# Running sums and routing on VectorE split and placed among the gated products, with one log table load moved forward

## The edit

In the scans of the running sums, a gated product of the shared expert is put between the two halves (k = 0 and k = 1) of each sum, and the products after them move up by one or two. The routing, done before in two blocks (after S0 and after S3), is cut in six: the top-4 search stands before S0, selection after S0, rank after S1, slots after S4, odds after S5 and shares after S6. TensorE's two count matmuls stand after four front products in place of three, and ScalarE's tanh of the odds after the second gate in place of the third. ScalarE gets a logarithm of a 128x1 constant into a scratch tile of its own, behind the turned columns of the next chunk. The norm and the products themselves are as before.

```diff
--- before.py
+++ after.py
@@ -162,6 +162,7 @@
         notfirst = sb("notfirst", [P, TT * E], F32)
         power = sb("power", [P, TT], F32)
         eps_c = sb("eps_c", [P, 1], F32)
+        log_one = sb("log_one", [P, 1], F32)
 
         filled = sb("filled", [P, E], F32)
         first_slot = sb("first_slot", [P, E], F32)
@@ -626,10 +627,10 @@
                     if turn.kind == "first":
                         pe.wait_ge(wlo_done, 3)
                     pe.wait_ge(*mid.at(turn, "ylo1"))
-                    front_up(0, 1, 2)
+                    front_up(0, 1, 2, 3)
                     if turn.shared:
                         counts()
-                    front_up(3, 4, 5, 6, 7)
+                    front_up(4, 5, 6, 7)
                 if turn.next:
 
                     pe.wait_ge(*norm1.at(turn, "b"))
@@ -789,7 +790,7 @@
                             upper([n + 3])
                     if turn.kind == "last":
                         upper_expert(n)
-                    if turn.front and turn.shared and n == 2:
+                    if turn.front and turn.shared and n == 1:
                         odds_tanh()
 
                 def odds_tanh():
@@ -849,6 +850,8 @@
                     turned(turn, "b")
                 if turn.next:
 
+                    nc.scalar.activation(log_one[:, :], eps_c[:, 0:1], ACT.Ln)
+
                     def take(part, to):
 
                         nc.scalar.copy(to[:, :, :], ring[:, slot_of(turn, part), :, :]).then_inc(*act_done.did(turn, part))
@@ -1005,7 +1008,7 @@
                 ins.then_inc(*routed.did(turn, event))
                 dve.wait_ge(*routed.at(turn, event))
 
-            def route_a(turn):
+            def route_top(turn):
 
                 dve.wait_ge(*logit_out.at(turn, "tanh"))
                 V.tensor_copy(lg[:, :, :], scr[:, 1, 0:TT * RW].rearrange("p (t r) -> p t r", t=TT)
@@ -1020,6 +1023,8 @@
                 fourth = top8[:, :, TOPK - 1:TOPK].to_broadcast([P, TT, E])
                 V.tensor_tensor(r3(GT), l, fourth, ALU.is_gt).then_inc(*routed.did(turn, "gt"))
                 link(turn, V.tensor_tensor(r3(EQ), l, fourth, ALU.is_equal), "eq")
+
+            def route_select(turn):
                 link(turn, V.tensor_reduce(rsm[:, 0, :], r3(GT), AX_X, ALU.add), "cgt")
                 link(turn, V.tensor_scalar(rsm[:, 1, :], rsm[:, 0, :], -1.0, float(TOPK), ALU.mult, ALU.add), "need")
                 link(turn, V.tensor_tensor_scan(rt[:, CEQ, :], notfirst[:, :], rt[:, EQ, :], 0.0, ALU.mult, ALU.add), "ceq")
@@ -1027,10 +1032,22 @@
                 link(turn, V.tensor_tensor(rt[:, TIE, :], rt[:, EQ, :], rt[:, OK, :], ALU.mult), "tie")
                 link(turn, V.tensor_tensor(rt[:, SEL, :], rt[:, GT, :], rt[:, TIE, :], ALU.add), "sel")
                 V.tensor_copy(selb[:, :], rt[:, SEL, :]).then_inc(*routed.did(turn, "selb"))
+
+            def route_rank(turn):
                 link(turn, V.tensor_tensor_scan(rt[:, RANK, :], notfirst[:, :], rt[:, SEL, :], 0.0, ALU.mult, ALU.add), "rank")
                 link(turn, V.tensor_tensor(rt[:, RSEL, :], rt[:, RANK, :], rt[:, SEL, :], ALU.mult), "rsel")
 
+            def route_a(turn):
+                route_top(turn)
+                route_select(turn)
+                route_rank(turn)
+
             def route_b(turn):
+                route_slots(turn)
+                route_odds(turn)
+                route_shares(turn)
+
+            def route_slots(turn):
 
                 dve.wait_ge(*scr_full.at(turn, "count"))
                 link(turn, V.tensor_copy(rt[:, OFF, 0:E], filled[:, :]), "off0")
@@ -1047,12 +1064,16 @@
                 dve.wait_ge(id_out, scattered({"steady": turn.t, "tail": CHUNKS - 2, "last": CHUNKS - 1}[turn.kind]))
                 V.tensor_copy(slot_u[:, :], slot_f[:, :, :].rearrange("p t k -> p (t k)")).then_inc(*routed.did(turn, "slotu"))
 
+            def route_odds(turn):
+
                 dve.wait_ge(*logit_out.at(turn, "odds"))
                 V.scalar_tensor_tensor(rt[:, NUM, :], odds[:, :], 1.0, rt[:, SEL, :], ALU.add, ALU.mult
                                        ).then_inc(*routed.did(turn, "num"))
                 link(turn, V.tensor_scalar(rt[:, DEN, :], odds[:, :], -1.0, 1.0, ALU.mult, ALU.add), "den")
                 link(turn, V.reciprocal(rt[:, DEN, :], rt[:, DEN, :]), "rec")
                 link(turn, V.tensor_tensor(rt[:, ODDS, :], rt[:, NUM, :], rt[:, DEN, :], ALU.mult), "odds")
+
+            def route_shares(turn):
                 shares = rt[:, ODDS, :].rearrange("p (t e) -> p t e", t=TT)
                 link(turn, V.tensor_reduce(total[:, 0, :], shares, AX_X, ALU.add), "all")
                 link(turn, V.reciprocal(total[:, 1, :], total[:, 0, :]), "inv")
@@ -1125,6 +1146,8 @@
                 note(V.scalar_tensor_tensor(packed[:, :], packed[:, :], 2.0, by4[:, :, 0], ALU.mult, ALU.add))
                 note(V.tensor_copy(others[:, :], packed[:, :]))
                 assert list_steps == LISTS_SET
+
+            ROUTING = [(route_select,), (route_rank,), (), (), (route_slots,), (route_odds,), (route_shares,)]
 
             def turn_(turn):
                 def shared_products(*tiles):
@@ -1154,30 +1177,31 @@
                     dve.wait_ge(*rms_done.at(turn, "w"))
                     V.tensor_tensor(vsb[:, :, :], vsb[:, :, :], ksb[:, :, :], ALU.mult).then_inc(*mid.did(turn, "wv"))
 
-                    def scans(to, of, end, name):
+                    def scans(to, of, end, name, between):
                         for k in range(KD):
                             for b in range(BATCH):
                                 i = V.tensor_tensor_scan(to[:, k, b * RUN:(b + 1) * RUN], ones_row[:, :],
                                                          of[:, k, b * RUN:(b + 1) * RUN], end[:, k, b:b + 1], ALU.mult, ALU.add)
+                            if k < KD - 1:
+                                shared_products(between)
                         i.then_inc(*mid.did(turn, name))
                         dve.wait_ge(*mid.at(turn, name))
                         V.tensor_copy(end[:, :, :], to[:, :, :].rearrange("p k (b r) -> p k b r", b=BATCH)[:, :, :, RUN - 1]
                                       ).then_inc(*mid.did(turn, name[:-3] + "end"))
                     if turn.kind != "first":
                         dve.wait_ge(*mid.before(turn, "kvend"))
-                    scans(wsum, ksb, wend, "wsum")
+                    scans(wsum, ksb, wend, "wsum", 0)
                     dve.wait_ge(*mid.at(turn, "wv"))
-                    shared_products(0)
-                    scans(kvsum, vsb, kvend, "kvsum")
-                    shared_products(1, 2)
+                    shared_products(1)
+                    scans(kvsum, vsb, kvend, "kvsum", 2)
+                    shared_products(3)
 
                     dve.wait_ge(*rms_done.at(turn, "eq"))
                     V.scalar_tensor_tensor(qsb[:, :, :], qsb[:, :, :], 1.0, wsum[:, :, :], ALU.add, ALU.mult
                                            ).then_inc(*mid.did(turn, "d"))
-                    shared_products(3)
+                    shared_products(4, 5)
                     dve.wait_ge(*mid.at(turn, "d"))
                     V.reciprocal(ksb[:, 0, :], qsb[:, 0, :]).then_inc(*mid.did(turn, "rec0"))
-                    shared_products(4, 5)
                     for k in range(KD):
                         if k:
                             V.reciprocal(ksb[:, k, :], qsb[:, k, :]).then_inc(*mid.did(turn, f"rec{k}"))
@@ -1200,13 +1224,14 @@
                         i.then_inc(*pair_done.did(turn, f"D{d}"))
                 if turn.front and turn.next:
                     first_norm(turn, 0)
+                if turn.front and turn.shared:
+                    route_top(turn)
                 if turn.front:
                     for f in range(FT):
                         product(turn, f"S{f}")
-                        if turn.shared and f == 0:
-                            route_a(turn)
-                        if turn.shared and f == 3:
-                            route_b(turn)
+                        if turn.shared and f < len(ROUTING):
+                            for part in ROUTING[f]:
+                                part(turn)
                         if turn.kind == "first" and f + 3 < len(PIECES):
                             lower_weights([f + 3])
                         if turn.next and f in (1, 2):
```

## The program it belongs to

```python
# attention part (x: 2 x 2048 x 256)
q, k, v = split(rms(layernorm(x)) @ w_qkv.T)
q, k = rms(q), rms(k)
w = exp(k)
y = sigmoid(q) * (cumsum(w * v) / (cumsum(w) + 1e-6))
u, g = split(y @ w_swiglu.T)            # 2 x 1024
x = x + layernorm(x) + (u * silu(g)) @ w_out.T
# feed-forward part, h = layernorm(x)
probs = softmax(h @ gate_w.T)           # 16 experts
top 4 of them, shared out to sum 1
shared = (silu(h @ Wg) * (h @ Wu)) @ Wd * sigmoid(h @ gate_vec)   # 704 wide
sparse = sum over the 4 experts of weight * expert(h)             # 176 wide
x = x + h + shared + sparse
```

## Where the time went without the edit

| | |
|---|---|
| median of 3 runs | 1100.91 us |
| the profiled execution's own time | 1092.88 us |
| its span | 1091.1 us |
| PE (TensorE) busy | 899.3 us, 82% |
| DVE (VectorE) busy | 738.9 us, 68% |
| ACT (ScalarE) busy | 485.2 us, 44% |
| POOL (GpSimd) busy | 609.0 us, 56% |
| mean granted TensorE clock | 0.933 of full |

### Its profile

How to read it: one execution, slowest core, us unless ns; L and a number is a source line. 1 busy time by engine, 2 the same in 40 slices (tenths; PEclk the granted TensorE clock), 3 DMA queues, 4 the chain that set the end, 5 groups by cost and what they waited for, 6 DMA issues and landing times.

```text
span 1091.1 us, 20747 instructions
## 1 busy us (share of the span) xinstructions
PE 899.3 (82%) x5352; PEld 795.7 (73%) x5353; DVE 738.9 (68%) x1893; ACT 485.2 (44%) x1007; POOL 609.0 (56%) x479
## 2 busy tenths in 40 slices
PE   3189989889889889889889896619999999999930
PEld 2068768768778778768778775519998989989920
DVE  4764874974975965965965854966776767767623
ACT  3454524525435435335335332345655655655510
POOL 4044337637548548538538455635776777767740
PEclk9689999999999999989989998859999999999965
DMA  7930012012012102102102105485777877778769
GB/s 291 332 128 18 3 39 85 22 38 87 19 38 87 35 22 87 47 10 87 48 10 87 36 20 208 166 294 110 130 137 124 133 126 131 133 126 132 116 138 365
DMA packets 78481, 115.79 MB, mean 106 GB/s; under 512 B 8784, under 2 KB 66256, under 8 KB 78064
## 3 DMA queue, kind: packets, MB, share of 16 engines
q1 hardware_dynamic: 50368, 73.28, 20.8%
q0 software_dynamic: 26928, 37.90, 19.4%
q10 hardware_dynamic: 1152, 4.19, 0.9%
HBM read 59.51 MB, written 65.27 MB: 114 GB/s over the span
## 4 chain that ended last, share of the span: by engine, by line
PE 32%; issue 29%; POOL 23%; DVE 7%; DMA 5%; ACT 2%; SPq 1%; DVEq 0%; POOLq 0%; ACTq 0%
PE ring L503 19%; POOL listed L1414 9%; POOL hid_lo L1359 9%; PE scr L503 5%; POOL res L1407 3%; PE ring L660 3%; DMA part<-sum_b 2%; PE ring L677 1%; PE scr L692 1%; PE scr L693 1%; DMA sum_a<-ysb,put_now 1%; PE ring L678 1%; SPq L492 1%; DMA wraw<-w 1%; DVE hid L991 1%
## 5 line engine op out<-in xcount | busy, mean ns | idle before, releaser
L1359 POOL TENSOR_TENSOR hid_lo<-hid,hid_hi 128x512 fp32r<-128x512 f32 x112 | 161.0, 1446 | 199.5 <-ACT hid_hi L762 199.1
L1426 POOL DMA_INDIRECT sum_a<-ysb,put_now x72 | 111.8, 1553 | 79.9 <-ACT ysb L888 56.4
L1414 POOL DMA_INDIRECT listed<-xrow,slot_u x128 | 132.8, 1037 | 37.2 <-issue 37.0
L503 PE MATMUL ring<-feat_hi,whi 128*128 128x512 f32 x288 | 119.1, 414 | 35.9 <-DVE hid L991 28.7
L503 PE MATMUL ring<-y_hi,whi 128*128 128x512 f32 x256 | 106.9, 418 | 50.5 <-DVE hid L991 25.8
L503 PE MATMUL ring<-whi,hid_hi 128*128 128x256 f32 x448 | 127.5, 285 | 1.9 <-POOL hid_lo L1359 1.9
L1426 POOL DMA_INDIRECT sum_b<-ysb,put_now x72 | 111.8, 1553 | 27.4 <-DMA sum_b<-ysb,put_now 13.8
L503 PE MATMUL ring<-wlo,hid_hi 128*128 128x256 f32 x448 | 126.7, 283 | 0.0
L503 PE MATMUL ring<-whi,hid_lo 128*128 128x256 f32 x448 | 126.7, 283 | 0.0
L769 ACT ACTIVATE gate<-ring 128x512 f32<-128x512 f32 x112 | 66.1, 597 | 119.4 <-PE ring L503 119.4
L762 ACT CAST hid_hi<-hid 128x512 fp32r<-128x512 f32 x112 | 69.0, 618 | 110.5 <-DVE hid L991 110.3
(11 more groups left out here) (204 smaller groups left out, 2336.7 us busy)
## 6 DMA issues: line engine op xcount, KB each, us to landing
xg<-listed SPq DMA_DIRECT2D x144, 144.0 KB
eraw<-w_rows SPq DMA_DIRECT2D x16, 608.0 KB, 9.2
w_rows<-w_up SPq DMA_DIRECT2D x1, 5632.0 KB, 22.6
xin<-x SPq DMA_DIRECT2D x8, 512.0 KB, 3.5
sum_b<-padrow SPq DMA_DIRECT2D x8, 512.0 KB, 3.8
sum_a<-x SPq DMA_DIRECT2D x8, 512.0 KB, 3.0
part<-sum_a SPq DMA_DIRECT2D x8, 512.0 KB, 12.5
part<-sum_b SPq DMA_DIRECT2D x8, 512.0 KB, 13.9
```

The source lines that it names most:

```text
L503: mm = pe.matmul(out, lhs[a], rhs[b], start=first and n == 0, stop=last and n == 2)
L1359: G.tensor_tensor(hid_lo[:, f, :], hid[:, silu.events[turn.kind].index(event) % 2, :], hid_hi[:, f, :].bitcast(F32), ALU.subtract).then_in ...
L1414: G.indirect_dma_start(out=listed, out_offset=bass.IndirectOffsetOnAxis(ap=slot_u[:, i:i + 1], axis=0), in_=xrow[:, i // TOPK, :], in_offs ...
L1426: G.indirect_dma_start(out=sums[j % SUMS], out_offset=bass.IndirectOffsetOnAxis(ap=put_now[:, at:at + 1], axis=0), in_=ysb[:, j, :], in_of ...
```

## On the chip

Run time went down by 1.6%.

The changed kernel takes 1081.43 us (median of 4 runs, 1078.92 to 1081.72), the kernel before 1098.42 us beside it (4 runs, 1095.85 to 1101.63). The ratio is 0.984, with a 95% interval of 0.980 to 0.988: faster by 1.6%, 17 us where about 35 were forecast. The profiled execution of the changed kernel took 1081.39 us, of the kernel before 1092.88; so the two traces differ by 11.5 us only, and the rest is spread between executions of the kernel before.

What follows compares the result with a forecast made beforehand. TensorE sets the pace in steady turns, its gaps all ending on VectorE. 1.7 + 3.5 + 0.2 = 5.4 us per turn, less about 0.4, gives 35 us over seven turns: 1066 us expected, between 1056 and 1082.

Steps and rivals of the forecast that it cites:

- the second largest term of the sum: Among the shared products of a turn: some 1.6 to 1.9 us won, entered in the sum as 1.7 us per turn.
- the term for the first half of a turn: Among the shared products, only what VectorE itself wins is kept: together some 1.6 to 1.9 us per turn.
- 3.6 us of closed gaps: Two TensorE gaps among the shared products, 2.16 and 1.45 us, should close with products between two halves of a scan.
- a new wait of about 2 us: TensorE, once its gaps among the shared products close, waits about 2 us for y_lo.
- VectorE's own idle time of 1.30 us: VectorE's idle time among the shared products, 1.30 us per turn, counted as won.
- 0.85 us by the earlier logarithm: ScalarE starts its logarithms 0.85 us earlier, as the 1.28 us table load moves into its idle time.
- the strongest way to the other side: Pieces among the scans delay VectorE's y chain, with waits for GpSimd's lower halves: 2 us more per turn, about 1115 us; slower 0.03.
- 3.7 us were to be won: TensorE's 3.52 us gap ahead of the eighth front product and 0.21 us wait for the selection close: 3.5 + 0.2 us.
- Tight spots in the second half: GpSimd's lower halves and the down product: about 0.4 us per turn taken off the gain.

## Review

### Why the prediction was right on the direction and only half on the size

The time fell, to 1081.43 us, inside the stated 1056 to 1082 us but at its very end; 17 us came in place of some 35. That it still fell inside is luck, as the second largest term of the sum (1.7 us per turn) came out with the wrong sign.

**The main cause of the gain is the routing in pieces.** Alone it gave 1073.75 us, a ratio of 0.978, where the whole change gave 0.984. The forecast had read it rightly: the product that frees the pair of the eighth front product stood behind the whole slot routing, which cost TensorE 3.52 us per turn, and that wait is gone.

**The main cause of the missing half is the split of the running sums**, with the products that moved up with it. With it undone within the whole change, the ratio falls from 0.984 to 0.972, and the mean steady turn from 78.80 to 76.36 us; made alone, the kernel becomes slower, with a ratio of 1.007 and 1105.8 us.

**The step that failed is the term for the first half of a turn.** The forecast saw that VectorE's chain, from the end of feat_lo (the lower half of the norm's columns) to the end of y_lo (the lower half of y), sets the start of the front products, that 3.6 us of closed gaps would not be kept, and that a new wait of about 2 us would come (2.44 us measured). But it credited the turn with 1.6 to 1.9 us there, from VectorE's own idle time of 1.30 us and 0.85 us by the earlier logarithm (2.15 us in sum; it gave no reason for taking less). The second part came: VectorE begins its chain 1.59 us after feat_lo in place of 2.46. The first did not: 1.15 us of idle time remained (0.46 for a gate, 0.69 for GpSimd's lower half). And the eight scans of a turn grew from 2.77 + 3.68 = 6.45 us to 3.01 + 5.19 = 8.20 us. Together -0.87 - 0.15 + 1.75 = +0.73 us, where the chain measured +0.64 (29.16 against 28.52). The forecast had taken the scans at their old lengths, in a place where three of GpSimd's lower halves now lie beside the kvsum scans in place of one. It had named this course as the strongest way to the other side: a delayed chain, with waits for GpSimd's lower halves. It put it at 2 us more per turn and gave a slower kernel 0.03.

For the two turns that were read, the account is this. The chain was to bring 1.7 us and cost 0.64. From y_lo to the end of the front products 3.7 us were to be won, and 2.67 were (26.48 to 23.81 us), with 1.6 us lost to half clock. Behind them 0.4 us were to be lost, and 1.49 were. That leaves 0.5 us for this turn (79.39 to 78.85) in place of 5.0; the mean of the six steady turns fell by 2.1 us, as the turn of before was the shortest of its six.

**Why the scans grew** was shown by leaving out most of GpSimd's work beside them: with the cut and the order kept, a kvsum scan took 735 ns in place of 1267, and the chain 27.03 us. With GpSimd's residual alone shortened it was 1084 ns, and the cause there too lies with the lower halves, which wait for the same products that now come earlier: the first of them no longer waited for the residual and ran ahead of the kvsum scans. The residual itself hardly stretches a scan, as the wsum scans beside it took 782 ns, and 754 with most of it left out. The Trainium skill, "SBUF — State Buffer", section "Who interferes with whom", says that a VectorE instruction with two inputs in SBUF contends with a GpSimd instruction that reads SBUF, and that the later one blocks. These traces agree for the kvsum scans, whose two inputs lie in SBUF, beside the lower halves. They do not for the wsum scans beside the residual, which reads SBUF as well: 782 against 754 ns is next to nothing, and here the measurement decides. A copy of four columns, with one input, took 1.09 us in place of 0.18 with the sums alone split, and ended within 0.02 us of the lower half beside it. The same section names copies among the instructions that can contend, in a mode with two ports, and no trace shows the mode of this one.

**The wait for y_lo has a second part, by order.** With the last two shared products ahead of both reciprocals, 9.36 us of VectorE work (284.51 to 293.87) lie between the last of them and the end of y_lo; in the kernel before it was 5.97 us (292.24 to 298.21), as one reciprocal of 3.35 us ran ahead of them. TensorE's work there did not grow. That this alone makes the wait is argued from the traces; it was not tried by itself. It would explain why the wait stayed at 2.2 to 2.4 us in all kernels with the new order but the filled one, and was absent with the old one.

**The clock was not in the forecast.** After, the granted clock fell to 0.50 once in each of the seven turns, in six of them behind the 2.44 us wait, at 1.5 to 1.9 us each (an estimate from turns with and without such a stretch: 78.9 to 79.3 against 77.4 us with the wait filled). The kernel before had such stretches too, in five of the seven turns and at changing places: behind its 3.5 us wait at 482.16, for one, and none in the turn that the forecast was read from. Over the seven turns, windows of 0.5 us show 27.3 us at half clock before and 23.9 us after. So in these two traces the clock does not explain the difference, but it explains why the turn that was read (79.4 us) was shorter than the mean (80.92). With the wait for y_lo filled by throwaway matmuls, the slow stretch went in every second turn to the next wait of 1.81 us, and the time stayed about the same (1079.54 us).

For the single parts the clock does count. With the routing alone in pieces the mean turn was 3.6 us shorter than before, of which 2.3 us is left between turns that lost nothing to half clock (79.4 and 77.1 us). With the sums undone the clock fell only twice in the seven turns; of the 2.44 us per turn that this saved, 1.5 us is the shorter chain (27.69 in place of 29.16 us), and the other 0.9 us, by an estimate, half clock that the wait for y_lo no longer brought. And the executions of the kernel before differ by it: on one chip they took 1089.67 to 1091.72 us at a mean granted clock of 0.936 to 0.939, and 1101.73 to 1103.60 us at 0.916. The 5.5 us between the gain of the medians (17 us) and that of the traces (11.5 us) may be of this kind.

**Tight spots in the second half** were put at 0.4 us and cost more: from the last front product to the first residual sum it is 8.32 us (317.68 to 326.00) in place of 6.83 (324.69 to 331.52), 1.23 us of it a wait of TensorE for the seventh front product, which stands on VectorE behind the slots and the odds.

**The early logarithm** brought what was forecast for it, 0.85 us per turn: the 1.28 us table load went into ScalarE's idle time, and beside the routing in pieces the chain fell from 28.49 to 27.69 us. The ratio fell from 0.978 to 0.972, on different chips and with overlapping intervals. It was not timed without the routing in pieces.

### What to carry to other kernels

When a gap of one engine is closed by reordering another, follow the second engine's whole chain to its next deadline: a gap that closes ahead of a deadline which does not move is worth nothing, and here closing it by the split of the sums cost 1.2% of the time. Take the lengths of moved instructions from stretches in which the same neighbour engines work, since an earlier result starts its consumers earlier, beside the next work of the engine that made it. Compare the mean of several turns, as the clock made turns of one kernel differ by up to 2.5 us here. And of a change in three parts, time the parts: here two of them together, without the third, were 1.2% better than all three.

### What was not expected of the hardware

VectorE's instructions were stretched beside GpSimd's lower halves by their own length and more: a kvsum scan took 735 ns in the mean with most of GpSimd's work left out and up to 1744 ns with the whole change, a 4-column copy 1.09 us in place of 0.18. Beside GpSimd's residual the wsum scans kept 782 ns. Over the kernel VectorE's same 1893 instructions were busy for 21.5 us more, of which the running sums are some 10 us and the routing's rank scan, at 1245 in place of 282 ns, 6.7 us; for this one the cause was not tried.

Waits of TensorE of 1.8 to 3.5 us between dense stretches came with half clock behind them in some turns and with none in others: after 3.52 us at 321.81 in the kernel before the clock stayed at 1.00, after 3.53 us at 482.16 it was at 0.50. Removing one such wait moved the slow stretch to another in every second turn; what decides it stays open here.
